# Class-token chain moved to an earlier place, and from PSUM bank 1 to bank 3, in a vision tower kernel

## Chip, cores and metric

The kernel runs on one core of a Trainium2 chip. The metric is the device time of one execution in microseconds (us); the change is judged by the ratio of the two kernels' times on the same chip.

## The reference

Four stages, in float32. Shortened:

```
pe   = conv(x, conv_w, 14x14 patches)            # 64 images, 6x6 patches, 256 channels
red  = mean of each 3x3 window; win = its 9 patches
q    = ln(red) @ wq;  k, v = ln(win) @ wkv       # attention of a window's mean on its 9 patches
lo   = red + softmax(q.k / 16) v @ proj + b      # 4 windows per image
cls  = class_emb
gq   = ln(cls) @ ga_wq                           # one vector, the same for all images
gatt = softmax(gq . (ln(lo) @ ga_wk) / 16)       # class token attends to the 4 windows
out  = [lo @ mod, cls + gatt (ln(lo) @ ga_wv) @ gproj]
h    = [cls_tok, out]                            # 6 tokens per image
h    = h + attention(ln(h)) @ Wp                 # 16 heads, causal, with a bias
h    = h + moe(ln(h))                            # 8 experts, each token takes 2
```

The class query `gq` depends on weights alone and meets the images only in `gatt`.

## The kernel before

The engines run programs written out by hand; what stands earlier in an engine's program runs earlier, and semaphores tie the engines together. The patches come in six groups of three tiles (conv0 to conv17). A group goes through: loading; a split into a high part (ScalarE, `patches_hi`) and a low part (VectorE for groups 0 to 2, GpSimd for 3 to 5: `patches_lo`, L1083 and L1086); 45 matmuls (`conv`, L429) on TensorE; a copy to `pe_rows` (ScalarE L804); moments (VectorE `group_moments`: L1197, L1201, and L1204, which writes `veps`); 1/sqrt (GpSimd `reciprocal_root`, L1054); transposes into banks 2 and 3 (`turn_group`, L453); their split (ScalarE L845, VectorE `turned_lo`, L1317), which drains the two banks; and 54 matmuls for keys and values (`keys_values`, L506). Groups 0 to 2 make the first window tile, 3 to 5 the second.

Per window tile there follow `window_mean` (moments of the mean on VectorE, 1/sqrt on GpSimd, `normalise` L1211 on VectorE), the transpose redT (L453) and the query q (L486) on TensorE; then on VectorE `window_scores(wt, k)` (L1237 and L1239, for group k of the tile), the softmax (last step L1254, `pn`), and products with the values on VectorE and GpSimd (L355 and L360), which `tail_agg` (L549, agg0 and agg1) sums and transposes on TensorE. Then come the class token's attention (it reads `u`), the token attention and the experts (L754, L767), each as a chain from engine to engine or bound by TensorE.

The class chain turns the class row and the token row (`crow`, 2 partitions) into the keys' side of the class query, `u`:

- VectorE moments of `crow`, GpSimd `reciprocal_root("class")`, VectorE `normalise` L1211
- TensorE `class_column`, 2 transposes (L515); VectorE L1362, L1363, L1365 make `tokT` and `clsT`
- TensorE `class_query` (L523); VectorE L1372, L1374 make `gqblk`
- TensorE `class_keys` (L533); VectorE L1381 makes `u`. L1383 then spreads `tokT` for the token attention

`FILLS` lists, per PSUM bank, the order in which it is filled. A fill may start (`wait_free`) only when every earlier entry of its bank's list has been drained. `LNS` gives the order of the moments on VectorE, and of the 1/sqrt on GpSimd, which wait for each other by counts.

Of the kernel before, what the change touches and what calls it, by code (L numbers as in the profile page):

```python
# [21 lines left out]
P = 128  # L22
# [79 lines left out]
CONV_BANK = [*range(GT)] + [(i + 1) % 2 for i in range(GT, TILES)]  # L102
FILLS = [
    [f"conv{i}" for i in range(TILES) if CONV_BANK[i] == 0] + ["agg0", "agg1", "lo1", "in0", "in1", "in2", "wp1"],
    [f"conv{i}" for i in range(TILES) if CONV_BANK[i] == 1] + ["clsT", "gq", "u", "proj0", "proj1", "mod1", "in0", "in1", "in2"],
    [f"conv{i}" for i in range(TILES) if CONV_BANK[i] == 2] + ["turn0", "turn1", "turn2", "redT0", "turn3", "turn4", "turn5", "redT1", "poolT0", "poolT1", "wp0", "mid1"],
    ["turn0", "turn1", "turn2", "q0", "turn3", "turn4", "turn5", "q1", "lo0", "qkv1", "mid0"],
    [f"kv{i}" for i in range(0, TILES, KV_BANKS)] + ["qkv_cls", "gvT", "qkv_pool", "router"],
    [f"kv{i}" for i in range(1, TILES, KV_BANKS)] + ["gscore", "ctx0", "ctx2", "mid2"],
    ["bv"] + [f"kv{i}" for i in range(2, TILES, KV_BANKS)] + ["mod0", "grep", "ctx1"],  # L110
# [8 lines left out]
def tower_kernel(nc, xa, xb, conv_w, tok_w, att_w, consts, biases, rows, ffn_w, out):  # L119
    ctx = ExitStack()  # L120
    with ctx:
# [184 lines left out]
        def wait_free(eng, b, name):  # L306

            n = FILLS[b].index(name)
            if n:
                eng.wait_ge(drained[b], n)  # L310

        def wait_full(eng, b, name):

            eng.wait_ge(filled[b], FILLS[b].index(name) + 1)

        def wait_copied(eng, b, name):

            eng.wait_ge(drained[b], FILLS[b].index(name) + 1)
# [101 lines left out]
        def _(pe):  # L420
# [89 lines left out]
            def class_column():  # L510

                wait_normed(pe, "class")
                wait_free(pe, 1, "clsT")
                for c in range(CC):
                    mm = pe.transpose(bank[1][:, 2 * c:2 * c + 2], crow[0:2, c * P:(c + 1) * P], ident[0:2, 0:2])  # L515
                mm.then_inc(filled[1], 1)

            def class_query():
                pe.wait_ge(cls_step, 1)
                wait_free(pe, 1, "gq")  # L520
                for m in range(CC):
                    for c in range(CC):
                        mm = pe.matmul(bank[1][:, m:m + 1], gwq[:, c, m * P:(m + 1) * P], clsT[:, c:c + 1],  # L523
                                       start=(c == 0), stop=(c == CC - 1))
                mm.then_inc(filled[1], 1)

            def class_keys():

                pe.wait_ge(cls_step, 2)
                wait_free(pe, 1, "u")  # L530
                for m in range(CC):
                    for c in range(CC):
                        mm = pe.matmul(bank[1][:, m * HL:(m + 1) * HL], gwkT[:, c, m * P:(m + 1) * P], gqblk[:, c, :],  # L533
                                       start=(c == 0), stop=(c == CC - 1))
                mm.then_inc(filled[1], 1)

            def tail_agg(wt, pieces):

# [64 lines left out]
            pe.wait_ge(tok_rest_in, 16)  # L603
            class_query()
# [5 lines left out]
            keys_values(GT * 5)  # L610
            class_keys()
            keys_values(GT * 5 + 1)
            keys_values(GT * 5 + 2)
# [76 lines left out]

            wait_copied(pe, 2, "poolT1")
            wait_copied(pe, 1, "u")
# [352 lines left out]
        def _(pool):  # L1046
# [85 lines left out]
            with_proj_bias(0)  # L1132
            window_sum(4)
            reciprocal_root("conv4", GT)
            reciprocal_root("class", 1, 2)
            window_sum(5)
            reciprocal_root("conv5", GT)
            reciprocal_root("red1", 1)
# [53 lines left out]
        def _(dve):  # L1192
# [142 lines left out]
            for k, (_, n) in enumerate(KCH):  # L1335
# [24 lines left out]
            wait_full(dve, 1, "clsT")  # L1360
            both_rows = bank[1][:, 0:2 * CC].rearrange("p (c r) -> p r c", r=2)
            dve.tensor_copy(tokT[:, :], both_rows[:, 1, :])  # L1362
            dve.tensor_tensor(clsm[:, :], both_rows[:, 0, :], w_tok("gq_g"), ALU.mult).then_inc(drained[1], 1)  # L1363
            wait_copied(dve, 1, "clsT")
            dve.tensor_tensor(clsT[:, :], clsm[:, :], w_tok("gq_b"), ALU.add).then_inc(cls_step, 1)  # L1365
# [5 lines left out]
            wait_full(dve, 1, "gq")  # L1371
            dve.tensor_scalar(gqc[:, :], bank[1][:, 0:CC], C ** -0.5, None, ALU.mult).then_inc(drained[1], 1)  # L1372
            wait_copied(dve, 1, "gq")
            dve.tensor_tensor(gqblk[:, :, :], const("headmask").rearrange("p (c h) -> p c h", c=CC),  # L1374
                              spread(gqc[:, :], 2, HL), ALU.mult).then_inc(cls_step, 1)
# [4 lines left out]
            wait_full(dve, 1, "u")  # L1380
            dve.tensor_copy(u[:, :, :].rearrange("p c h -> p (c h)"), bank[1][:, 0:CC * HL]).then_inc(drained[1], 1)  # L1381
# [281 lines left out]
```

## Time and profile before

| | us |
|---|---|
| median of 3 runs | 231.69 (230.04 to 232.41) |
| the profiled execution | 230.04 |
| its span, first to last instruction | 228.3 |
| TensorE busy | 202.4 (89%) |
| VectorE, ScalarE, GpSimd busy | 157.0, 101.3, 95.7 |
| mean granted TensorE clock | 0.993 |

The profiled execution is the fastest of the three runs; 1.7 us of it lie outside its span. PE is TensorE, PEld its weight loads, DVE VectorE, ACT ScalarE, POOL GpSimd, SP the engine that issues loads; a q behind an engine means its queue. In rows of a timeline the columns are start, duration, engine, line, operation, output and inputs, and in brackets how long the engine idled before it and what ended that. A row with x above 1 is several instructions. Records of TensorE overlap their neighbours by about 0.1 us.

### The profile page before, as it was taken

How to read it: one execution, taken by the hardware profiler on the slowest of the kernel's cores; microseconds unless marked ns; L12 is line 12 of the kernel's file. 1: busy time of each engine (PE TensorE's matmuls, PEld its weight loads, DVE VectorE, ACT ScalarE, POOL GpSimd, SP SyncE). 2: the span in 40 equal slices, each digit the busy share in tenths (PEclk: the TensorE clock that was granted, in tenths of full speed). 3: DMA queues.
4: the chain of work that ended last, by engine and by line, in shares of the span. 5: the costliest groups of instructions: out<-in, count | busy, mean ns of one | idle time of the engine just before them, and what ended most of it. 6: DMA issues, size and time to landing. Idle time of an engine off the chain costs nothing.

```text
span 228.3 us, 3936 instructions
## 1 busy us (share of the span) xinstructions
PE 202.4 (89%) x1332; PEld 186.4 (82%) x1332; DVE 157.0 (69%) x357; ACT 101.3 (44%) x225; POOL 95.7 (42%) x100
## 2 busy tenths in 40 slices
PE   1889979989999965878588889999999999999983
PEld 1888969877988845746376789999999999999983
DVE  2565880668388789477987599577856786867641
ACT  3665581825254633325221177283718371717120
POOL 0046099995236934355554314333333333333200
PEclk9999999999999998899999999999999999999999
DMA  6999920009400000000000004272534253400004
GB/s 219 342 384 372 317 95 3 3 17 364 173 0 1 3 0 0 0 0 0 1 3 0 0 3 157 120 279 38 239 97 179 41 235 82 194 0 0 3 0 69
DMA packets 4890, 23.01 MB, mean 101 GB/s; under 512 B 694, under 2 KB 2444, under 8 KB 3724
## 3 DMA queue, kind: packets, MB, share of 16 engines
q1 hardware_dynamic: 3960, 21.26, 26.8%
q10 hardware_dynamic: 916, 1.58, 2.0%
q8 instruction: 8, 0.13, 0.2%
q14 instruction: 6, 0.05, 0.1%
HBM read 22.44 MB, written 0.39 MB: 100 GB/s over the span
## 4 chain that ended last, share of the span: by engine, by line
PE 60%; DVE 13%; POOL 10%; issue 6%; ACT 4%; DMA 2%; SPq 2%; ACTq 0%; DVEq 0%; POOLq 0%
PE bank L754 25%; PE bank L767 15%; PE bank L506 5%; PE bank L429 4%; POOL split L1083 3%; POOL window L1068 3%; DMA raw<-xb 2%; PE bank L644 2%; DVE kv_rows L1237 2%; POOL rstd L1054 2%; PE bank L549 2%; PE bank L453 2%; DVE window L1211 2%; PE bank L653 1%; SPq L350 1%
## 5 line engine op out<-in xcount | busy, mean ns | idle before, releaser
L754 PE MATMUL bank<-split 128*128 128x322 f32 x384 | 59.2, 314 | 0.6 <-DVE vprod L1565 0.6
L754 PEld LDWEIGHTS bank<-split 128*128 128x128 f32 x384 | 57.6, 188 | 0.9 <-issue 0.9
L1182 POOL TENSOR_TENSOR split<-raw,split 128x256 fp32r<-128x256 f32 x32 | 29.0, 908 | 56.6 <-DVE split L1518 56.6
L767 PE MATMUL bank<-split 128*128 128x256 f32 x288 | 36.1, 283 | 0.6 <-DVE split L1571 0.6
L767 PEld LDWEIGHTS bank<-split 128*128 128x128 f32 x288 | 35.4, 192 | 0.8 <-DVE split L1571 0.8
L429 PE MATMUL bank<-split 128*128 128x256 f32 (+1 forms) x225 | 28.3, 284 | 1.8 <-POOL split L1086 1.2
L429 PEld LDWEIGHTS bank<-split 128*128 128x128 f32 (+1 forms) x225 | 27.5, 191 | 2.5 <-POOL split L1086 1.7
L506 PE MATMUL bank<-split 128*128 128x512 f32 x108 | 26.9, 399 | 0.0
L1021 ACT ACTIVATE vprod<-bank 128x322 f32<-128x322 f32 x32 | 13.9, 436 | 24.7 <-PE bank L754 24.6
L1565 DVE TENSOR_TENSOR vprod<-bank,vprod 128x322 f32<-128x322 f32 x32 | 15.7, 491 | 11.9 <-PE bank L754 8.3
L506 PEld LDWEIGHTS bank<-split 128*128 128x128 f32 x108 | 19.8, 188 | 3.9
L1513 DVE TENSOR_TENSOR split<-raw,split 128x512 fp32r<-128x512 f32 x29 | 20.7, 712 | 2.4 <-ACT split L891 2.3
L1029 ACT CAST split<-vprod 128x322 fp32r<-128x322 f32 x32 | 14.8, 463 | 16.3 <-DVE vprod L1565 16.2
L1054 POOL TENSOR_TENSOR rstd<-veps,mhalf 128x1 f32<-128x1 f32 (+2 forms) x17 | 11.3, 670 | 25.4 <-DVE veps L1204 25.2
L891 ACT CAST split<-raw 128x512 fp32r<-128x512 f32 x32 | 19.5, 614 | 2.6 <-DMA raw<-ffn_w 2.6
L1197 DVE BATCH_NORM_STATS2 stats<-pe_rows 128x6 f32<-128x256 f32 x24 | 9.0, 417 | 14.6 <-ACT pe_rows L804 14.4
L1557 DVE SCALAR_TENSOR_TENSOR pe_rows<-bank,wgt,pe_rows 128x256 f32<-128x256 f32 x24 | 11.2, 479 | 11.1 <-PE bank L767 11.1
L1571 DVE TENSOR_TENSOR split<-vprod,split 128x322 fp32r<-128x322 f32 x32 | 15.9, 497 | 1.4 <-ACT split L1029 1.4
L865 ACT ACTIVATE kv_rows<-bank,rstd 128x512 f32<-128x512 f32 x18 | 12.0, 691 | 8.4 <-PE bank L506 8.4
L1068 POOL TENSOR_TENSOR window<-window,pe_rows 128x256 f32<-128x256 f32 x14 | 11.7, 836 | 9.2 <-ACT pe_rows L804 8.1
L804 ACT COPY pe_rows<-bank 128x256 f32<-128x256 f32 x18 | 6.5, 374 | 19.0 <-PE bank L429 18.1
L444 PE MATMUL bank<-split 128*128 128x256 f32 (+1 forms) x45 | 8.2, 356 | 5.3 <-ACT split L818 5.3
(165 smaller groups left out, 287.4 us busy)
## 6 DMA issues: line engine op xcount, KB each, us to landing
raw<-ffn_w SPq DMA_DIRECT2D x8, 1536.0 KB, 6.5
raw<-xa SPq DMA_DIRECT2D x5, 768.0 KB
tok<-tok_w SPq DMA_DIRECT2D x1, 1536.0 KB, 12.9
tok<-tok_w SPq DMA_DIRECT2D x1, 776.0 KB, 6.7
raw<-xa ACTq DMA_DIRECT2D x1, 576.0 KB, 5.4
raw<-xb SPq DMA_DIRECT2D x6, 96.0 KB
att<-att_w SPq DMA_DIRECT2D x1, 488.0 KB, 14.4
raw<-conv_w SPq DMA_DIRECT2D x1, 384.0 KB, 5.9
```

The source lines that it names most:

```text
L429: mm = pe.matmul(bank[b][:, 0:C], xs[0:n, g % 2, px, a:a + P], cws[0:n, pw, k, :], start=(k == 0 and m == 0), stop=(k == len(KCH) - 1 and ...
L506: mm = pe.matmul(bank[b][:, :], lns[:, g % 2, px, a:a + P], wkvs[:, pw, aw:aw + 2 * C], start=(c == 0 and m == 0), stop=(c == CC - 1 and m ...
L754: mm = pe.matmul(bank[b][:, 0:NCOL], aws[:, q, pw, a:a + P], ms[:, px, c, FIRST:ROWS], start=(c == 0 and m == 0), stop=(c == CC - 1 and m ...
L767: mm = pe.matmul(bank[b][:, 0:C], hids[:, px, s * FQ + q, a:a + P], bws[:, s, pw, q * C:(q + 1) * C], start=(q == 0 and m == 0), stop=(q = ...
L891: act.copy(aws[:, q, HI, :], a_raw[:, slot, q, :]).then_inc(a_hi, 1)
L1029: act.copy(hids[:, HI, s * FQ + q, FIRST:ROWS], hidf[:, q % 2, :]).then_inc(hid_hi, 1)
L1054: pool.tensor_tensor(rstd[0:parts, k, 0:n], veps[0:parts, k, 0:n], mhalf[0:parts, 0:n], ALU.pow).then_inc(rstd_done, 1)
L1068: pool.tensor_tensor(redsum[:, wt, :], pe_rows[:, wt, 0, :] if n == 1 else redsum[:, wt, :], pe_rows[:, wt, n, :], ALU.add).then_inc(sum_s ...
L1182: pool.tensor_tensor(bws[:, s, LO, q * C:(q + 1) * C], b_raw[:, s, q, :], bws[:, s, HI, q * C:(q + 1) * C].bitcast(F32), ALU.subtract).the ...
L1513: dve.tensor_tensor(aws[:, q, LO, :], a_raw[:, slot, q, :], aws[:, q, HI, :].bitcast(F32), ALU.subtract).then_inc(a_split, 1)
L1565: dve.tensor_tensor(hidf[:, q % 2, :], bank[5 + q % 2][:, 0:NCOL], sg[:, q % 2, :], ALU.mult).then_inc(hid_done, 1)
L1571: dve.tensor_tensor(hids[:, LO, s * FQ + q, FIRST:ROWS], hidf[:, q % 2, :], hids[:, HI, s * FQ + q, FIRST:ROWS].bitcast(F32), ALU.subtract ...
```

## The change

Nothing is computed differently. The class chain's steps stand earlier on each engine, and its three fills use bank 3 in place of bank 1:

- moments and `normalise` of `crow` on VectorE: between the moments of groups 1 and 2 (they were in and behind those of group 4). GpSimd's 1/sqrt: right ahead of `patches_lo(3)` (it was behind that of conv4).
- `class_column`: on TensorE between keys and values of group 0 and conv group 3 (was behind turn 4); `clsT` on VectorE behind `turned_lo(1)`.
- `class_query`: between keys and values of group 1 and conv12 (was behind turn 5); `gqblk` on VectorE behind `window_mean(0)`.
- `class_keys`: between keys and values of group 2 and conv group 5 (was inside keys and values of group 5); `u` on VectorE ahead of the moments of group 5.

```diff
-LNS = ["conv0", "conv1", "conv2", "conv3", "red0", "conv4", "class", "conv5", "red1",
+LNS = ["conv0", "conv1", "class", "conv2", "conv3", "red0", "conv4", "conv5", "red1",
...
-    [conv.. bank 1] + ["clsT", "gq", "u", "proj0", "proj1", "mod1", "in0", "in1", "in2"],
+    [conv.. bank 1] + ["proj0", "proj1", "mod1", "in0", "in1", "in2"],
...
-    ["turn0", "turn1", "turn2", "q0", "turn3", "turn4", "turn5", "q1", "lo0", "qkv1", "mid0"],
+    ["turn0", "turn1", "clsT", "turn2", "gq", "q0", "turn3", "u", "turn4", "turn5", "q1", "lo0", "qkv1", "mid0"],
...
     pool.tensor_tensor(base[:, :], base[:, :], gpb[:, :], ALU.add).then_inc(base_done, 1)
+    reciprocal_root("class", 1, 2)
     patches_lo(3)
...
     group_moments(1)
+    dve.wait_ge(con_in, 32)
+    moments("class", [crow[0:2, :]], 2)
+    normalise("class", [crow[0:2, :]], [crow[0:2, :]], 2)
     group_moments(2)
     turned_lo(1)
+    wait_full(dve, 3, "clsT")
...
     group_moments(3)
     turned_lo(2)
     window_mean(0)
+    wait_full(dve, 3, "gq")
...
     keys_values_group(0)
+    class_column()
     conv_group(3)
     turn_group(2)
     keys_values_group(1)
+    pe.wait_ge(tok_rest_in, 16)
+    class_query()
     conv(GT * 4)
...
     keys_values_group(2)
+    class_keys()
     conv_group(5)
     turn_group(4)
-    class_column()
     keys_values_group(3)
```

VectorE's program about the moments of group 2, before (`pe_rows` are a group's rows, `bank` are the turned rows):

```order
L1204 TENSOR_SCALAR veps<-mv 128x3
L1197 BN_STATS stats<-pe_rows 128x6 x3
L1201 BN_AGGR mv<-stats 128x2 x3
L1204 TENSOR_SCALAR veps<-mv 128x3
L1317 TENSOR_TENSOR split<-bank,split 128x384 x2
```

The same place in the change:

```order
L1202 TENSOR_SCALAR veps<-mv 128x3
L1195 BN_STATS stats<-crow 2x6
L1199 BN_AGGR mv<-stats 2x2
L1202 TENSOR_SCALAR veps<-mv 2x1
L1209 TENSOR_SCALAR crow<-crow,mv,rstd 2x256
L1195 BN_STATS stats<-pe_rows 128x6 x3
L1199 BN_AGGR mv<-stats 128x2 x3
L1202 TENSOR_SCALAR veps<-mv 128x3
L1315 TENSOR_TENSOR split<-bank,split 128x384 x2
L1350 COPY tokT<-bank 128x2
```

Four class instructions now stand between the moments of group 1 and those of group 2, ahead of `turned_lo(1)`.

TensorE's program between the keys and values of group 0 and conv group 3, the piece of the difference:

```order
 L506 MATMUL bank6<-split 128x512 x5
+L515 MATMUL bank3<-con,crow 128x2 [waits drained3,normed_done]
+L515 MATMUL bank3<-con,crow 128x2
 L429 MATMUL bank0<-split 128x256 [waits drained0,x_split_pool]
 L429 MATMUL bank0<-split 128x256 x14
```

The two transposes of the class row now stand ahead of all of conv group 3, and wait for `normed_done` and for bank 3.

GpSimd's program at the same time, in the change (L1121 is the sum for `base`, before at L1123):

```order
L1121 TENSOR_TENSOR base<-base,gpb 128x256
L1052 TENSOR_TENSOR rstd<-veps,mhalf 2x1
L1081 TENSOR_TENSOR split<-raw,split 128x1536
L1084 TENSOR_TENSOR split<-raw,split 76x384
```

The second of these rows is new there; before, the large subtraction followed the sum at once.

## Rows read from the trace of the kernel before

**Rows 1.** The page, part 4: the chain that ended last, by engine.
```profile
PE 60%; DVE 13%; POOL 10%; issue 6%; ACT 4%; DMA 2%; SPq 2%; ACTq 0%; DVEq 0%; POOLq 0%
```
**Rows 2.** The chain in order of time (start, us, what), 28 to 34 us.
```profile
28.12 0.87 POOL rstd L1054
...
29.70 3.47 POOL split L1083
...
33.25 1.00 POOL split L1086
```
**Rows 3.** Timeline of TensorE, 28 to 50 us.
```profile
28.71 4.34 PE L506 MATMUL bank<-split 128*128 128x512 f32 x18
34.30 5.65 PE L429 MATMUL bank<-split 128*128 128x256 f32 x45 [1.25 <-POOL split L1086]
...
49.29 0.44 PE L453 MATMUL bank<-con,window 128*128 128x128 f32 x2 [0.96 <-DVE window L1211]
```
**Rows 4.** Timeline of VectorE, 28 to 58 us.
```profile
29.09 1.08 DVE L1197 BATCH_NORM_STATS2 stats<-pe_rows 128x6 f32<-128x256 f32 x3 [1.05 <-ACT pe_rows L804]
...
30.55 2.64 DVE L1204 TENSOR_SCALAR veps<-mv 128x3 f32<-128x3 f32 x1
33.11 1.01 DVE L1317 TENSOR_TENSOR split<-bank,split 128x384 fp32r<-128x384 f32 x2
...
45.68 3.56 DVE L1211 TENSOR_SCALAR window<-window,mv,rstd 128x256 f32<-128x256 f32 x1 [1.29 <-POOL rstd L1054]
...
53.61 0.41 DVE L1197 BATCH_NORM_STATS2 stats<-crow 2x6 f32<-2x256 f32 x1
...
57.09 0.39 DVE L1211 TENSOR_SCALAR crow<-crow,mv,rstd 2x256 f32<-2x256 f32 x1
```
**Rows 5.** The chain in order of time, 63 to 73 us.
```profile
63.58 0.21 PE bank L515 x2
...
68.76 0.79 PE bank L523 x8
...
72.46 0.42 PE bank L453 x2
```
**Rows 6.** Timeline of VectorE, 71 to 82 us.
```profile
71.61 0.23 DVE L1254 TENSOR_TENSOR pn<-pr,srec 128x72 f32<-128x72 f32 x1
...
75.84 2.53 DVE L1237 TENSOR_TENSOR kv_rows<-kv_rows,window 128x768 f32<-128x768 f32 x1 [1.53 <-ACT window L854]
...
79.28 1.63 DVE L1237 TENSOR_TENSOR kv_rows<-kv_rows,window 128x768 f32<-128x768 f32 x1
...
81.89 0.30 DVE L1383 COPY tok<-tokT 128x256 f32<-128x256 f32 x1
```
**Rows 7.** Timeline of GpSimd, 75 to 88 us.
```profile
75.73 1.83 POOL L360 TENSOR_TENSOR vprod<-vprod 128x768 f32<-128x768 f32 x1
77.64 2.45 POOL L360 TENSOR_TENSOR vprod<-vprod 128x768 f32<-128x768 f32 x1
80.06 1.99 POOL L1144 TENSOR_TENSOR split<-raw,split 128x512 fp32r<-128x512 f32 x1
...
85.89 2.25 POOL L355 TENSOR_TENSOR vprod<-kv_rows,pn 128x768 f32<-128x768 f32 x1 [3.85 <-DVE pn L1254]
```
**Rows 8.** Timeline of TensorE, 80 to 114 us.
```profile
80.24 1.58 PE L549 MATMUL bank<-con,vprod 128*128 128x128 f32 x12
...
83.50 0.92 PE L628 MATMUL bank<-att,tok 128*128 128x224 f32 x4
88.29 4.54 PE L549 MATMUL bank<-con,vprod 128*128 128x128 f32 x24 [3.87 <-POOL vprod L355]
...
113.22 0.44 PE L453 MATMUL bank<-con,pe_rows 128*128 128x128 f32 x2 [2.18 <-DVE pe_rows L1211]
```
**Rows 9.** TensorE by stretches: stretch, us, busy (instructions), granted clock, DMA share, GB/s.
```profile
88.00:92.00 4.00, 3.71 (x21) 0.64 0.00 0
...
109.00:113.00 4.00, 2.04 (x10) 1.00 0.01 2
```

More of the change, by code:

```diff
@@ L104 @@
     [f"conv{i}" for i in range(TILES) if CONV_BANK[i] == 0] + ["agg0", "agg1", "lo1", "in0", "in1", "in2", "wp1"],
-    [f"conv{i}" for i in range(TILES) if CONV_BANK[i] == 1] + ["clsT", "gq", "u", "proj0", "proj1", "mod1", "in0", "in1", "in2"],
+    [f"conv{i}" for i in range(TILES) if CONV_BANK[i] == 1] + ["proj0", "proj1", "mod1", "in0", "in1", "in2"],
     [f"conv{i}" for i in range(TILES) if CONV_BANK[i] == 2] + ["turn0", "turn1", "turn2", "redT0", "turn3", "turn4", "turn5", "redT1", "poolT0", "poolT1", "wp0", "mid1"],
-    ["turn0", "turn1", "turn2", "q0", "turn3", "turn4", "turn5", "q1", "lo0", "qkv1", "mid0"],
+    ["turn0", "turn1", "clsT", "turn2", "gq", "q0", "turn3", "u", "turn4", "turn5", "q1", "lo0", "qkv1", "mid0"],
     [f"kv{i}" for i in range(0, TILES, KV_BANKS)] + ["qkv_cls", "gvT", "qkv_pool", "router"],
@@ L512, in class_column @@
                 wait_normed(pe, "class")
-                wait_free(pe, 1, "clsT")
+                wait_free(pe, 3, "clsT")
                 for c in range(CC):
-                    mm = pe.transpose(bank[1][:, 2 * c:2 * c + 2], crow[0:2, c * P:(c + 1) * P], ident[0:2, 0:2])
-                mm.then_inc(filled[1], 1)
+                    mm = pe.transpose(bank[3][:, 2 * c:2 * c + 2], crow[0:2, c * P:(c + 1) * P], ident[0:2, 0:2])
+                mm.then_inc(filled[3], 1)
             def class_query():
                 pe.wait_ge(cls_step, 1)
-                wait_free(pe, 1, "gq")
+                wait_free(pe, 3, "gq")
                 for m in range(CC):
                     for c in range(CC):
-                        mm = pe.matmul(bank[1][:, m:m + 1], gwq[:, c, m * P:(m + 1) * P], clsT[:, c:c + 1],
+                        mm = pe.matmul(bank[3][:, m:m + 1], gwq[:, c, m * P:(m + 1) * P], clsT[:, c:c + 1],
                                        start=(c == 0), stop=(c == CC - 1))
-                mm.then_inc(filled[1], 1)
+                mm.then_inc(filled[3], 1)
             def class_keys():
                 pe.wait_ge(cls_step, 2)
-                wait_free(pe, 1, "u")
+                wait_free(pe, 3, "u")
                 for m in range(CC):
                     for c in range(CC):
-                        mm = pe.matmul(bank[1][:, m * HL:(m + 1) * HL], gwkT[:, c, m * P:(m + 1) * P], gqblk[:, c, :],
+                        mm = pe.matmul(bank[3][:, m * HL:(m + 1) * HL], gwkT[:, c, m * P:(m + 1) * P], gqblk[:, c, :],
                                        start=(c == 0), stop=(c == CC - 1))
-                mm.then_inc(filled[1], 1)
+                mm.then_inc(filled[3], 1)
             def tail_agg(wt, pieces):
@@ L609, in _ @@
             window_query(1)
[L610 to L613, printed above, removed]
+            keys_values_group(5)
             def turn_in(j):
@@ L692, in _ @@
             wait_copied(pe, 2, "poolT1")
-            wait_copied(pe, 1, "u")
+            wait_copied(pe, 3, "u")
             wait_free(pe, 5, "gscore")
@@ L1134, in _ @@
             reciprocal_root("conv4", GT)
-            reciprocal_root("class", 1, 2)
             window_sum(5)
@@ L1343, in _ @@
             group_moments(1)
+            dve.wait_ge(con_in, 32)
+            moments("class", [crow[0:2, :]], 2)
+            normalise("class", [crow[0:2, :]], [crow[0:2, :]], 2)
             group_moments(2)
             turned_lo(1)
+            wait_full(dve, 3, "clsT")
+            both_rows = bank[3][:, 0:2 * CC].rearrange("p (c r) -> p r c", r=2)
+            dve.tensor_copy(tokT[:, :], both_rows[:, 1, :])
+            dve.tensor_tensor(clsm[:, :], both_rows[:, 0, :], w_tok("gq_g"), ALU.mult).then_inc(drained[3], 1)
+            wait_copied(dve, 3, "clsT")
+            dve.tensor_tensor(clsT[:, :], clsm[:, :], w_tok("gq_b"), ALU.add).then_inc(cls_step, 1)
             group_moments(3)
@@ L1349, in _ @@
             window_mean(0)
+            wait_full(dve, 3, "gq")
+            dve.tensor_scalar(gqc[:, :], bank[3][:, 0:CC], C ** -0.5, None, ALU.mult).then_inc(drained[3], 1)
+            wait_copied(dve, 3, "gq")
+            dve.tensor_tensor(gqblk[:, :, :], const("headmask").rearrange("p (c h) -> p c h", c=CC),
+                              spread(gqc[:, :], 2, HL), ALU.mult).then_inc(cls_step, 1)
             group_moments(4)
-            dve.wait_ge(con_in, 32)
-            moments("class", [crow[0:2, :]], 2)
             turned_lo(3)
             window_scores(0, 0)
-            normalise("class", [crow[0:2, :]], [crow[0:2, :]], 2)
             window_scores(0, 1)
+            wait_full(dve, 3, "u")
+            dve.tensor_copy(u[:, :, :].rearrange("p c h -> p (c h)"), bank[3][:, 0:CC * HL]).then_inc(drained[3], 1)
             group_moments(5)
             turned_lo(4)
[L1360 to L1365, printed above, removed]
             window_scores(0, 2)
@@ L1370, in _ @@
             turned_lo(5)
[L1371 to L1375, printed above, removed]
             dve.wait_ge(soft_step, SOFT)
@@ L1379, in _ @@
             window_scores(1, 1)
-            wait_full(dve, 1, "u")
-            dve.tensor_copy(u[:, :, :].rearrange("p c h -> p (c h)"), bank[1][:, 0:CC * HL]).then_inc(drained[1], 1)
             wait_full(dve, 3, "q1")
```

2 lines of the change are left out of this document (removed).

## Prediction

> **What bounds the kernel now.** I read the page's chain first [rows 1]: TensorE holds 60% of the span, VectorE 13%, GpSimd 10%. So most of the time is TensorE's, and what counts is where it waits for the other two. The chain in order of time and the timelines show three such places ahead of the experts. (a) Conv group 3 waits 1.25 us for GpSimd, whose queue from 28.12 to 34.25 is 1/sqrt, `base`, then the low part of group 3 (3.47 and 1.00 us) [rows 2, 3]. (b) The transpose redT0 waits 0.96 us for VectorE's L1211 [rows 3]. (c) agg1 waits 3.87 us for GpSimd's L355 [rows 8], which waits for the second tile's softmax; this follows from VectorE's scores, which start when q1 comes at about 75.8 [rows 6, 7]. From 49.29 to 72.46 TensorE works without a stop, so a delay put in at the first two places goes through to q1.
>
> **A hold between VectorE and GpSimd decides this change.** L1204 handles 3 numbers per partition and takes 2.64 us at 30.55; it ends at 33.19, when GpSimd's L1083 ends at 33.17 [rows 2, 4]. L1211 on 128x256 takes 3.56 us at 45.68, where GpSimd had just started the L1083 of group 5; the same line on `crow`, with GpSimd idle, takes 0.39 [rows 4]. L1237 takes 2.53 and 1.63 us beside the two L360 [rows 6, 7]. L1317, which reads a PSUM bank, takes its plain 1.01 us for two beside L1086 [rows 2, 4]. So an instruction of VectorE whose operands all lie in SBUF stands still until GpSimd's current one ends, and then finishes in 0.02 to 0.8 us.
>
> 2. *1/sqrt of the class ahead of `patches_lo(3)`.* One more L1054 on GpSimd, at most the 0.87 of the 128x3 one [rows 2]; I take 0.55 for one number. GpSimd's L1083 starts at about 30.2 instead of 29.7, and the low part of group 3 is ready at 34.8 instead of 34.25.
>
> 3. *`normalise` of the class.* Its 1/sqrt and the L1083 behind it are neighbours in GpSimd's queue, exactly as for red0, where L1211 lost the race by 0.1 us. So L1211 on `crow` starts at 30.3 and stands until L1083 ends at 33.7: 3.5 us where 0.39 are its own. Behind it in VectorE's queue are the moments of group 2 (1.08 + 0.35 us), `veps` (held a little by GpSimd's next sum, to 35.6) and `turned_lo(1)` (1.01): it ends at 36.5, where it ended at 34.1.
>
> 4. *`class_column` on TensorE.* It waits for the class row (33.85), and, since clsT follows turn1 in bank 3, for `turned_lo(1)`: 36.5. With 0.21 us for itself [rows 5], conv group 3 starts at 36.75 instead of 34.30: **+2.45 us**. All of TensorE's, ScalarE's and later VectorE's work is queued behind this. GpSimd's own half us is covered by it.
>
> 5. *`class_query` ahead of conv12.* 0.79 us [rows 5]. The wait for redT0 (0.96) goes, as L1211 of red0 comes only 1.5 us later (VectorE's moments of group 3 move by 2.45, GpSimd catches up 0.9 of it) and TensorE 3.2 later. At redT0: 2.45 + 0.79 - 0.96 = +2.28.
>
> 6. *`class_keys` ahead of conv group 5*: another 0.79, at +3.07. *What goes*: class_column's 0.21 and class_query's 0.79 between 63 and 70 us [rows 5]. At redT1, and so at q1: +2.07. The moved steps' waits (gqblk, bank 3 of turn 3) are over by a microsecond or more. The class_keys taken out of the keys and values of group 5 give nothing, as VectorE is still on earlier scores then.
>
> 7. *Second tile's scores.* q1 is copied at 75.75 + 2.07 = 77.8. The first tile's softmax, which releases GpSimd, moves by 3.07 less 0.43 of class instructions that are gone from ahead of it: pn ends at 71.84 + 2.64 = 74.5 [rows 6], and GpSimd's two L355 and two L360 come 2.6 us later or more. The two L1237 are still each held by an L360: chain of 0.95 (L1239) and 0.8 (rest of a held L1237) gives GpSimd's second L360 from 81.8 to 83.5, VectorE's second L1239 to 82.7. Then L1383, all in SBUF. Either it is held to 83.6, so that GpSimd's L1144 (1.1 us without a hold) goes first and the last L1237 ends at 85.6 instead of 83.06: **+2.5**. Or a copy is not held and the L1237 ends at 84.3: **+1.2**. Before it took 0.30 us and ended 0.14 after L1144 did [rows 6, 7], as held ones do, so I take +2.5, at 0.6 to 0.4. The 0.1 of `u` is in both.
>
> **TensorE's clock adds or takes a term.** Before, TensorE idled 3.87 us ahead of agg1, and the granted clock then was 0.64 of full in 88 to 92 us, stretches of it at the lower of the two levels (1.2 GHz); the 24 products of agg1 took 4.54 us [rows 8, 9]. Twelve alike (agg0) took 1.58 [rows 8] at 2.4 GHz, so 24 cost 3.16 and this fall is worth 1.4 us. A wait of 2.18 us ahead of 113.22 brought none [rows 8, 9]. The change makes a new idle stretch, 33.05 to 36.55, 3.5 us long, nearer to the 3.87: a fall in conv group 3, +1.4, at 0.55. And agg0 with what follows moves by 3.4 (it waits for the second L360), so the stretch ahead of agg1 shrinks from 3.87 to 3.0 (or 1.8): the old fall stays, or goes for -1.4, half and half.
>
> Sum for the likeliest case: +2.5, one of the two falls there: **+2.5 us**, 230.04 + 2.5 = 232.5 for an execution like the profiled one. That one is the fastest of three, 1.65 below the median, so on the median's scale it is 231.69 + 2.5 = **234.2**. Behind agg1 every chain is serial, and no instruction of it changes: the shift passes to the end.
>
> **Rivals.**
>
> - *Both falls*: +3.9, 235.6 (0.14). *No fall*: +1.1, 232.8 (0.12).
> - *L1383 is not held*: -0.1, +1.2 or +2.6 by the falls; 231.6, 232.9, 234.3 (0.08, 0.17, 0.09).
> - *VectorE wins the race, or a 2-partition instruction is not held* (the other side: no slower). Against it: rows 4 show GpSimd first. Then `crow` is done by 30.7, `turned_lo(1)` ends at 35.0 at most (`veps` is still held by L1083), conv group 3 starts at 35.3 at most, +1.0, redT0 at +0.5 to +1.0, q1 at +0.3 to +0.8; no new idle stretch. With step 7 that is -0.1 to +1.2, less 1.4 if the late fall goes: about 0, 231.7. It decides for itself if the class `normalise` reads under 0.5 us. 0.12.
> - *The last scores miss GpSimd.* The holds in the two L1237 cost 1.6 + 0.7 = 2.3 us now. If q1 came after both L360 had ended (past 82.4), VectorE would run free; it is due at 77.8, so 0.03.
>
> **How the numbers follow.** A held L1211 has 0.85, a held L1383 0.6 of that; with the falls this leaves the forecast 0.25, the largest of the cases, and 0.34 with the near one at +2.6. Two runs of this kernel differ by up to 1%, about 2.3 us, which is what a measurement can tell from no change. The forecast lies on that border, half of its chance (0.17) goes to each side, both falls (0.14) go to slower, and 0.06 more of the cases between; the rest is within 1%, but for 0.07 of the lowest cases with scatter. So slower 0.37, same 0.56, faster 0.07. Range: from no lost race and no fall (-1.5: 230.2) to both falls (+3.9) with the tail of the runs' scatter: 230.2 to 236.2.
>
> **What would show it.** Right: L1211 on `crow` takes 3 us or more beside an L1083; L515's first record waits for L1317 and starts near 36.5; no wait for L1211 at redT0; both L1237 of the second tile at 1.5 us or more; the clock of 37 to 42 us below 1.00 or not. Wrong: a short L1211 on `crow`; conv group 3 still waiting for L1086; a wait ahead of class_query or class_keys, which would mean that bank 3 or gqblk is late and cost more than I have.

## The result, and the profile after

The change makes the kernel slower: 234.76 us median of 20 runs against 231.33 of 20, which is 3.4 us, and the ratio is 1.0174 (95% interval 1.0147 to 1.0200), which is 4.0 us. The ratio and its interval, here and below, leave out the slow runs, those over 1.5% above the fastest of their kernel: six of the 20 before and one of the 20 after, so that it stands above the ratio of the medians. The profiled execution took 234.87 us, with a span of 233.1. The forecast was +2.5 us (234.2), with +3.9 (235.6) for the case in which TensorE's clock falls twice. The trace shows the second case, with both falls and +3.90 us up to agg1; the median lies between the two forecasts.

Both kernels' executions differ in how often the clock falls, and the mean granted clock of an execution tells it. At a mean of 0.985 the median is 230.3 us before (15 executions, from the runs beside the experiments) and 233.5 after (7); at 0.978 it is 231.6 (17) and 234.5 (17). Executions at 0.993 exist only before (10, at 229.3 us). So at an equal clock the change costs 2.9 to 3.2 us, and its best executions have one fall more than the best of before.

The page after, part 2 (the granted clock in 40 slices) and part 4 (the chain by engine):

```profile
PEclk9999997999999998899999859999999999999999
...
PE 64%; DVE 13%; issue 9%; POOL 4%; ACT 4%; DMA 2%; SPq 2%; ACTq 0%; DVEq 0%; POOLq 0%
```

GpSimd's share of the chain fell from 10% [rows 1] to 4%: conv group 3 no longer waits for its subtraction, and redT0 no longer waits for L1211 behind one. The slice with a 7 (35 to 41 us) is new.

Timeline of GpSimd after, 28 to 33 us, and then of VectorE, 29 to 36 us:

```profile
28.79 0.55 POOL L1052 TENSOR_TENSOR rstd<-veps,mhalf 2x1 f32<-2x1 f32 x1
29.32 3.49 POOL L1081 TENSOR_TENSOR split<-raw,split 128x1536 fp32r<-128x1536 f32 x1
32.88 0.99 POOL L1084 TENSOR_TENSOR split<-raw,split 76x384 fp32r<-76x384 f32 x1
```
```profile
29.37 3.58 DVE L1209 TENSOR_SCALAR crow<-crow,mv,rstd 2x256 f32<-2x256 f32 x1 [1.50 <-POOL rstd L1052]
32.88 1.06 DVE L1195 BATCH_NORM_STATS2 stats<-pe_rows 128x6 f32<-128x256 f32 x3
...
34.50 1.01 DVE L1315 TENSOR_TENSOR split<-bank,split 128x384 fp32r<-128x384 f32 x2
```

The normalise of two partitions (L1209, before L1211) loses by 0.05 us to the large subtraction (L1081) and stands until it ends, 3.58 us where [rows 4] has 0.39. The moments of group 2 and `turned_lo(1)` (L1315) come behind it. Timeline of TensorE after, 35 to 92 us:

```profile
35.65 0.25 PE L515 MATMUL bank<-con,crow 2*128 2x2 f32 x2 [3.46 <-DVE split L1315]
35.85 7.11 PE L429 MATMUL bank<-split 128*128 128x256 f32 x45
...
52.04 0.38 PE L453 MATMUL bank<-con,window 128*128 128x128 f32 x2
...
75.60 0.41 PE L453 MATMUL bank<-con,window 128*128 128x128 f32 x2 [0.91 <-DVE split L1315]
...
91.32 4.41 PE L549 MATMUL bank<-con,vprod 128*128 128x128 f32 x24 [3.86 <-POOL vprod L355]
```

TensorE waits 3.46 us for bank 3 ahead of class_column, where it waited 1.25 for GpSimd [rows 3]. The class row itself was ready at 32.95 (29.37 + 3.58), and `turned_lo(1)`, which drains the bank, ended at 35.51: the last 2.6 us of the wait are for the bank. Conv group 3 then takes 7.11 us for the same 45 products (5.65 in [rows 3]). The wait at redT0 is gone, redT1 has a new one of 0.91 us, and the wait ahead of agg1 is what it was (3.86 us; 3.87 in [rows 8]). The granted clock of TensorE after, by stretches:

```profile
36.00:40.00 4.00, 4.00 (x22) 0.57 0.00 0
...
91.00:95.00 4.00, 3.68 (x19) 0.57 0.02 4
132.00:136.00 4.00, 4.00 (x16) 0.50 0.00 0
```

The third fall, at 132 us, is in this execution of the change and not in the profiled one of before; it is one of those that come and go.

The whole trace after lies 0.87 us early, since the first loads landed sooner. So places are counted below from the start of GpSimd's 1/sqrt of conv1 (28.12 us before, 27.25 after), the last common event ahead of the change. Counted so, redT0 moved from 21.17 to 24.79 (+3.62), redT1 from 44.34 to 48.35 (+4.01) and agg1 from 60.17 to 64.07 (**+3.90**): that is as much as the 3.4 to 4.0 us of the whole time, so nothing more need be lost behind agg1 (run 9 comes back to this).

### The profile page after: what moved, and what is told of

It reads as the page before. It is cut to its first block, busy times and chain, and to the rows that moved or that the text cites. A ratio compares the mean times of both kernels' runs of the same rounds, so it can differ in the third digit from the quotient of the medians.

```text
span 233.1 us, 3936 instructions
## 1 busy us (share of the span) xinstructions
PE 205.5 (88%) x1332; PEld 190.2 (82%) x1332; DVE 158.8 (68%) x357; ACT 101.4 (44%) x225; POOL 95.6 (41%) x100
## 4 chain that ended last, share of the span: by engine, by line
PE 64%; DVE 13%; issue 9%; POOL 4%; ACT 4%; DMA 2%; SPq 2%; ACTq 0%; DVEq 0%; POOLq 0%
PE bank L752 26%; PE bank L765 14%; PE bank L429 9%; PE bank L506 4%; PE bank L642 2%; DVE kv_rows L1235 2%; DMA raw<-xb 2%; POOL rstd L1052 2%; PE bank L549 2%; DVE stats L1195 2%; PE bank L651 1%; POOL window L1066 1%; SPq L350 1%; PE bank L453 1%; PE bank L672 1%
## 5 line engine op out<-in xcount | busy, mean ns | idle before, releaser
L752 PE MATMUL bank<-split 128*128 128x322 f32 x384 | 60.8, 320 | 0.0
L752 PEld LDWEIGHTS bank<-split 128*128 128x128 f32 x384 | 59.5, 195 | 0.0
L765 PEld LDWEIGHTS bank<-split 128*128 128x128 f32 x288 | 35.4, 192 | 0.8 <-DVE split L1570 0.8
L429 PE MATMUL bank<-split 128*128 128x256 f32 (+1 forms) x225 | 29.9, 294 | 0.7 <-DVE split L1294 0.7
L429 PEld LDWEIGHTS bank<-split 128*128 128x128 f32 (+1 forms) x225 | 28.8, 201 | 0.8 <-DVE split L1294 0.8
L506 PEld LDWEIGHTS bank<-split 128*128 128x128 f32 x108 | 19.8, 188 | 3.9
L1512 DVE TENSOR_TENSOR split<-raw,split 128x512 fp32r<-128x512 f32 x29 | 20.1, 692 | 2.2 <-ACT split L889 2.1
L1195 DVE BATCH_NORM_STATS2 stats<-pe_rows 128x6 f32<-128x256 f32 x24 | 9.0, 415 | 15.2 <-ACT pe_rows L802 15.0
L444 PE MATMUL bank<-split 128*128 128x256 f32 (+1 forms) x45 | 7.8, 342 | 4.7 <-ACT split L816 4.7
```

What stands on the lines that cost most here:

```text
L429: mm = pe.matmul(bank[b][:, 0:C], xs[0:n, g % 2, px, a:a + P], cws[0:n, pw, k, :], start=(k == 0 and m == 0), stop=(k == len(KCH) - 1 and ...
L506: mm = pe.matmul(bank[b][:, :], lns[:, g % 2, px, a:a + P], wkvs[:, pw, aw:aw + 2 * C], start=(c == 0 and m == 0), stop=(c == CC - 1 and m ...
L752: mm = pe.matmul(bank[b][:, 0:NCOL], aws[:, q, pw, a:a + P], ms[:, px, c, FIRST:ROWS], start=(c == 0 and m == 0), stop=(c == CC - 1 and m ...
L765: mm = pe.matmul(bank[b][:, 0:C], hids[:, px, s * FQ + q, a:a + P], bws[:, s, pw, q * C:(q + 1) * C], start=(q == 0 and m == 0), stop=(q = ...
L1512: dve.tensor_tensor(aws[:, q, LO, :], a_raw[:, slot, q, :], aws[:, q, HI, :].bitcast(F32), ALU.subtract).then_inc(a_split, 1)
```

## Experiments

Each was profiled once and timed beside the kernel before, whose own median was 232.40 us beside runs 1 to 4, 231.53 beside 5 to 8 and 231.35 beside 9 and 10 (three chips). So a median of the table is compared with these, and not with that of another group. The median, the ratio, and the places counted as above:

| kernel | redT0 | redT1 | agg1 | agg1 against before | median us | ratio (95%) |
|---|---|---|---|---|---|---|
| before | 21.17 | 44.34 | 60.17 | | 231.33 | |
| the change | 24.79 | 48.35 | 64.07 | +3.90 | 234.76 | 1.0174 (1.0147 to 1.0200) |
| e1_root_first | 24.79 | 48.35 | 64.08 | +3.91 | 234.80 | 1.0218 (1.0190 to 1.0247) |
| e2_column_late | 21.86 | 45.42 | 61.15 | +0.98 | 233.52 | 1.0155 (1.0098 to 1.0212) |
| e3_norm_only | 21.64 | 44.81 | 60.65 | +0.48 | 232.17 | 1.0048 (1.0002 to 1.0093) |
| e4_fill_early | 23.34 | 46.89 | 62.62 | +2.45 | 233.85 | 1.0174 (1.0138 to 1.0209) |
| e5_norm_behind | 21.81 | 45.37 | 61.09 | +0.92 | 233.00 | 1.0093 (1.0054 to 1.0132) |
| e6_fill_agg1 | 21.18 | 44.35 | 60.18 | +0.01 | 230.45 | 0.9987 (0.9956 to 1.0018) |
| e7_turned_first | 26.14 | 49.00 | 66.11 | +5.94 | 235.24 | 1.0185 (1.0120 to 1.0250) |
| e8_fill_both | 21.18 | 44.33 | 60.16 | -0.01 | 229.28 | 0.9941 (0.9902 to 0.9979) |
| e9_change_filled | 23.34 | 46.89 | 62.63 | +2.46 | 231.61 | 1.0036 (0.9998 to 1.0075) |
| e10_fill_more | 21.15 | 44.30 | 60.11 | -0.06 | 229.52 | 0.9943 (0.9907 to 0.9979) |

The profiled executions of runs 6 and 8 had more falls behind agg1 than most of their others; only their places up to agg1 are compared. The places repeat within 0.06 us from chip to chip as long as the clock does the same; the ratios hold the falls behind agg1 too, which scatter. So I read mechanisms from the places, and whole effects from the ratios.

**1. The 1/sqrt one step earlier (a miss).**

```diff
             reciprocal_root("conv1", GT)
+            reciprocal_root("class", 1, 2)
             pool.wait_ge(bias_in, 64)
             pool.wait_ge(init_done, 3)
             pool.tensor_tensor(base[:, :], base[:, :], gpb[:, :], ALU.add).then_inc(base_done, 1)
-            reciprocal_root("class", 1, 2)
             patches_lo(3)
```

> The changed kernel, with GpSimd's 1/sqrt of the class one step earlier, ahead of the sum for base instead of right ahead of patches_lo(3). Theory (the lost race for GpSimd's current instruction holds the class normalise for 3.5 us, and class_column behind it delays conv group 3): the normalise falls from 3.58 us to under 1.0 us (it can only be held by the 0.74 us sum), TensorE's wait ahead of class_column falls from 3.46 to about 1.9 us (turned_lo(1) then waits for veps, held to the end of the large subtraction), the clock does not fall in conv group 3 (5.65 us instead of 7.11), and the time is 2.5 to 3.5 us below the changed kernel's, ratio to before 1.000 to 1.006. Rival (the bank 3 order or the added steps on TensorE cost the time, not the hold): ratio stays at 1.013 to 1.018.

Nothing moved. Timeline of VectorE, then of GpSimd, 29 to 34 us:

```profile
29.57 4.27 DVE L1209 TENSOR_SCALAR crow<-crow,mv,rstd 2x256 f32<-2x256 f32 x1 [0.80 <-POOL rstd L1052]
```
```profile
29.51 0.73 POOL L1122 TENSOR_TENSOR base<-base,gpb 128x256 f32<-128x256 f32 x1
30.21 3.49 POOL L1081 TENSOR_TENSOR split<-raw,split 128x1536 fp32r<-128x1536 f32 x1
```

The ratio is 1.0218, where 1.000 to 1.006 was expected. The normalise now lost to the sum, and when the sum ended at 30.24 the subtraction, recorded from 30.21, went on ahead of it: 4.27 us. I had taken it that a held instruction starts when GpSimd's current one ends. In the change it did, where 0.07 us lie between GpSimd's two records (32.81 and 32.88); here there is no such gap, but that the gap decides is not shown. The theory is neither shown nor refuted by this run, as the hold was not taken away.

**2. class_column behind conv group 3.**

```diff
             keys_values_group(0)
-            class_column()
             conv_group(3)
+            class_column()
             turn_group(2)
```

> The changed kernel, with class_column on TensorE behind conv group 3 instead of ahead of it. VectorE and GpSimd keep their order, so the normalise of the class row is still held for 3.5 us. Theory (the hold costs only because conv group 3 is queued behind class_column): conv group 3 waits for GpSimd's subtraction as before, about 1.8 us, its 45 products take 5.65 us at full clock, turn 2 in bank 3 waits some 0.5 us more for clsT's drain, and the ratio to before is 1.000 to 1.008. Rival (VectorE's 3.5 us themselves are on the path): ratio above 1.012.

VectorE's normalise is held as in the change, but conv group 3 waits for GpSimd only. Timeline of VectorE, then of TensorE, 29 to 40 us:

```profile
29.74 3.58 DVE L1209 TENSOR_SCALAR crow<-crow,mv,rstd 2x256 f32<-2x256 f32 x1 [1.50 <-POOL rstd L1052]
```
```profile
34.30 5.66 PE L429 MATMUL bank<-split 128*128 128x256 f32 x45 [1.74 <-POOL split L1084]
39.89 0.28 PE L515 MATMUL bank<-con,crow 2*128 2x2 f32 x2
```

In this stretch the clock stays up, redT0 is at +0.69 and agg1 at +0.98: 2.9 of the 3.9 us are gone. So up to agg1 the hold costs through the queue on TensorE, not by itself. The ratio does not say so: 1.0155 is above the 1.000 to 1.008 expected and in the rival's range. Three of its six executions had a mean clock of 0.971, the one at 0.985 took 231.82 us (before 230.3), and the medians are 1.1 us apart. That the rest of the ratio is falls behind agg1 is likely and not shown.

**3. The normalise early, all else as before.**

```diff
 (in the kernel before, with LNS and GpSimd's order of the change)
+            reciprocal_root("class", 1, 2)
             patches_lo(3)
...
             group_moments(1)
+            dve.wait_ge(con_in, 32)
+            moments("class", [crow[0:2, :]], 2)
+            normalise("class", [crow[0:2, :]], [crow[0:2, :]], 2)
             group_moments(2)
```

> The kernel before, with only the moments, the 1/sqrt and the normalise of the class row moved to where the change has them; TensorE's program and the banks are as before. Theory: the normalise is held for 3.5 us here too, but turned_lo(1) ends at about 36.5 us, ahead of turn 2 at 40, so nothing waits for it; the low part of group 3 comes 0.55 us later on GpSimd, which delays conv group 3 and redT0 by as much. Ratio 1.000 to 1.004. Rival (the hold by itself costs): ratio 1.01 or more.

Timeline of VectorE, then of TensorE, 29 to 40 us:

```profile
29.98 3.58 DVE L1211 TENSOR_SCALAR crow<-crow,mv,rstd 2x256 f32<-2x256 f32 x1 [1.50 <-POOL rstd L1054]
```
```profile
34.54 5.66 PE L429 MATMUL bank<-split 128*128 128x256 f32 x45 [1.74 <-POOL split L1086]
```

The same hold, and +0.48 at agg1: GpSimd's 0.55 us for one more 1/sqrt, which goes through conv group 3 and redT0. The ratio of 1.0048 (1.0002 to 1.0093) is a little above the 1.000 to 1.004 expected, and its interval ends below the rival's 1.01. The same execution shows something of the clock, in the timeline of TensorE, 72 to 95 us:

```profile
88.52 3.32 PE L549 MATMUL bank<-con,vprod 128*128 128x128 f32 x24 [3.88 <-POOL vprod L355]
```

TensorE idled 3.88 us ahead of agg1, as it did in the kernel before, and this time the clock did not fall there: the 24 products took 3.32 us instead of 4.54 [rows 8].

**4. The change with TensorE kept at work ahead of class_column.**

```diff
             keys_values_group(0)
+            for _ in range(6):
+                pe.matmul(bank[7][:, 0:C], ident, wq[:, 0, :], start=True, stop=True)
             class_column()
```

> The changed kernel, with six products of 128x256 into the idle bank 7 on TensorE between the keys and values of group 0 and class_column, whose results nobody reads. Theory (the idle stretch lowers the clock in conv group 3, worth 1.4 us): the products lie in the wait, the granted clock stays at 1.00 through conv group 3, which takes 5.65 us instead of 7.11, and the time is 1.4 us below the changed kernel's, ratio to before 1.009 to 1.013. Rival (the clock fall is a matter of chance or is made up later at redT0): no difference from the changed kernel, 1.015 to 1.018.

Timeline of TensorE, 32 to 42 us (L589 are the added products):

```profile
32.38 2.75 PE L589 MATMUL bank<-tok,con 128*128 128x256 f32 x12
36.01 0.25 PE L515 MATMUL bank<-con,crow 2*128 2x2 f32 x2 [0.87 <-DVE split L1317]
36.19 5.65 PE L429 MATMUL bank<-split 128*128 128x256 f32 x45
```

class_column starts where it did, conv group 3 takes 5.65 us, and agg1 is at +2.45, 1.45 us sooner than in the change. That is the early fall's price. The ratio did not show it: 1.0174 is the change's own, in the range of the rival (1.015 to 1.018) and above the 1.009 to 1.013 expected. In the profiled execution agg1 took 5.46 us, against 4.41 in the change, so that 1.05 of the 1.45 us were lost again at once, and the clock fell a second time between 112 and 124 us. Whether other executions lose it the same way this run does not tell; run 9 fills these waits too.

**5. The normalise behind turned_lo(1).**

```diff
             moments("class", [crow[0:2, :]], 2)
-            normalise("class", [crow[0:2, :]], [crow[0:2, :]], 2)
             group_moments(2)
             turned_lo(1)
+            normalise("class", [crow[0:2, :]], [crow[0:2, :]], 2)
```

> The changed kernel, with VectorE's normalise of the class row behind turned_lo(1) instead of ahead of the moments of group 2; all else as in the change. Theory (what costs is that turned_lo(1) stands behind an instruction that waits for GpSimd): turned_lo(1) ends about 34.1 us as before, the normalise finds GpSimd's short sums and is held for under 2 us, TensorE's wait ahead of class_column falls from 3.46 to 2 us or a little more, the clock stays at 1.00 through conv group 3, and agg1 comes 2 to 3 us sooner than in the changed kernel; ratio to before 1.000 to 1.010. Rival (VectorE waits for any gap in GpSimd's queue, so the normalise is held until the sums are over, near 37 us): conv group 3 starts no sooner than in the change and the ratio stays above 1.013.

Timeline of VectorE, then of TensorE, 33 to 40 us:

```profile
33.01 1.01 DVE L1315 TENSOR_TENSOR split<-bank,split 128x384 fp32r<-128x384 f32 x2
33.94 0.39 DVE L1209 TENSOR_SCALAR crow<-crow,mv,rstd 2x256 f32<-2x256 f32 x1
```
```profile
34.39 0.28 PE L515 MATMUL bank<-con,crow 2*128 2x2 f32 x2 [1.94 <-DVE crow L1209]
34.60 5.64 PE L429 MATMUL bank<-split 128*128 128x256 f32 x45
```

The normalise takes its own 0.39 us, TensorE waits 1.94 instead of 3.46, the clock stays up, and agg1 is at +0.92. Three microseconds of the change's 3.9 up to agg1 hang on the place of this one instruction, 1.45 of them by the clock (run 4). Median 233.00 (of seven; the one at clock 0.993 took 230.32, against 229.3 before), ratio 1.0093, within the 1.000 to 1.010 expected.

**6. Before, with TensorE kept at work ahead of agg1.**

```diff
             qkv("qkv_cls")
+            wait_copied(pe, 6, "kv14")
+            keep_clock(6, 7)
             tail_agg(1, (*range(2 * GT, NW), *range(GT)))
```

> The kernel before, with seven products of 128x256 into the idle bank 6 on TensorE between the token query and agg1, whose results nobody reads. Theory (the idle stretch ahead of agg1 lowers the clock, worth 1.4 us): agg1 takes 3.2 us, at full clock, and the time is 1.0 to 1.4 us below before, ratio 0.993 to 0.997. Rival (the clock falls somewhere in the serial stretch from 88 to 130 us in any case, and the fillers only move it): agg1 is faster, but the mean granted clock and the ratio stay, 0.998 to 1.002.

Timeline of TensorE, 84 to 93 us (L674 are the added products):

```profile
84.76 3.19 PE L674 MATMUL bank<-att,con 128*128 128x256 f32 x14
88.80 3.32 PE L549 MATMUL bank<-con,vprod 128*128 128x128 f32 x24 [0.85 <-POOL vprod L355]
```

agg1 takes 3.32 us instead of 4.54 [rows 8]. The ratio is 0.9987 (0.9956 to 1.0018), the rival's value and not the 0.993 to 0.997 expected, though the median is 1.1 us lower than that of before beside it. In the profiled execution the clock fell between 112 and 124 us instead. Over all executions the clock was higher, though: nine of 12 have a mean of 0.985 or more, against nine of 24 before. So agg1's fall goes, and not each time for another; the ratio alone does not tell how often.

**7. turned_lo(5) ahead of the softmax's end, in the change.**

```diff
             window_mean(1)
-            window_weights(0)
             turned_lo(5)
+            window_weights(0)
```

> The changed kernel, with VectorE's turned_lo(5) ahead of the last three steps of the first tile's softmax instead of behind them. It tests a wait that the prediction lacked: redT1 fills bank 2 behind turn 5 and waited 0.91 us for turned_lo(5). Theory: that wait falls under 0.3 us and q1 comes 0.7 us sooner; GpSimd's value products start 1.0 us later, so the second L360 runs longer past q1, and the copy of the token columns or the last scores are held by it: agg1 between 0.5 us sooner and 1.5 us later than in the changed kernel. Rival (q1 sets agg1): agg1 0.7 us sooner, ratio 1.014.

redT1 waits 0.22 us instead of 0.91, so it was turned_lo(5) that held it. From redT0 to redT1 it is 22.86 us instead of 23.56, from redT1 to agg1 17.11 instead of 15.72: 0.7 us won, 1.4 lost. In this execution the early fall was longer too (conv group 3 8.38 us instead of 7.11), which is the rest of the +5.94; without it agg1 comes 0.7 to 0.8 us later than in the change, inside what was expected. Timeline of VectorE, then of GpSimd, 81 to 89 us:

```profile
85.83 0.91 DVE L1382 COPY tok<-tokT 128x256 f32<-128x256 f32 x1
86.66 2.02 DVE L1235 TENSOR_TENSOR kv_rows<-kv_rows,window 128x768 f32<-128x768 f32 x1
```
```profile
81.67 4.91 POOL L360 TENSOR_TENSOR vprod<-vprod 128x768 f32<-128x768 f32 x2
86.55 1.32 POOL L1142 TENSOR_TENSOR split<-raw,split 128x512 fp32r<-128x512 f32 x1
```

The copy (before L1383) is held to the end of the second L360, and the last scores behind it by L1142: the case "L1383 is held" of the prediction, which the change itself does not have.

**8. Before, kept at work in both long waits.**

```diff
 (as 6, and)
-            keep_clock(6, 4)
+            keep_clock(6, 8)
             turn_in(2)
```

> The kernel before with the same seven products ahead of agg1, and four more (eight instead of four) into bank 6 ahead of the transpose of the third token tile, where TensorE idled 2.18 us. Theory (idle stretches bring the falls, each about 1.2 us): mean granted clock above 0.99 in most runs and ratio 0.985 to 0.995. Rival (falls in the serial stretch come from the many short waits, not from the long ones): clock and ratio as with the fillers ahead of agg1 alone.

Ratio 0.9941 (0.9902 to 0.9979), median 229.28: faster than both kernels, against before by 1.4 us by the ratio and 2.3 by the medians. Eight of 12 executions have a mean clock of 0.99 or more, and the four with no fall at all took 228.0 to 229.3 us. So the long waits bring a part of the falls, and filling them pays. That filling both pays more than filling the one of run 6 is likely (the medians are 1.2 us apart, on one chip), but the intervals of the two ratios overlap.

**9. The change with all fillers.**

> The changed kernel with all three sets of unread products that earlier runs tried apart: six ahead of class_column, seven ahead of agg1, four more ahead of the third token tile. Theory (the change costs 2.45 us in waits and work up to agg1, and the rest of its loss is TensorE's clock): the time is 2.4 us above that of the kernel before with the same late fillers, 231.6 us or a ratio to before of 1.003 to 1.008, agg1 starts 2.45 us later than before, counted from the 1/sqrt of conv1, and takes 3.2 us. Rival (the change also costs something behind agg1): ratio over 1.012.

It is the change with the edits of 4, 6 and 8. Timeline of TensorE, 33 to 42 us:

```profile
36.67 0.25 PE L515 MATMUL bank<-con,crow 2*128 2x2 f32 x2 [0.88 <-DVE split L1319]
36.86 5.66 PE L429 MATMUL bank<-split 128*128 128x256 f32 x45
```

231.61 us, ratio 1.0036 (0.9998 to 1.0075), agg1 at +2.46. Against run 8, the same late fillers on the kernel before, on another chip, it is 2.33 us slower (the scatter of the two sets of 12 leaves 1.0 to 3.6, at 95%). Where the clock did not fall at all (mean 1.00) the medians are 231.0 (five executions) and 229.0 (four), 2.0 apart. The change itself has no execution above 0.985 in 37, so the stretch ahead of class_column, once filled, no longer brings its fall in these five. So nothing that these runs can tell is lost behind agg1, and with the clock out of the way the change costs 2.0 to 2.5 us.

**10. Before, with short fillers as well.** The edit is that of run 8, and `keep_clock(1, 1)` ahead of each `out_proj` and of the first `router`.

> The kernel before with the fillers ahead of agg1 and of the third token tile, and one more product of 128x256 into bank 1 ahead of each of the three output projections and of the first router product, into waits of 0.35 to 0.79 us. Theory (short waits bring the falls that are left): mean granted clock 1.00 in nearly all runs and ratio 0.988 to 0.992. Rival (the product of about 0.5 us is as long as the waits and delays the chain): no faster than without, 0.994 or more.

229.52 us, ratio 0.9943: no faster than run 8, where 0.988 to 0.992 was expected. The clock is at 0.99 or more in all 12 executions (8 of 12 in run 8), which suggests that the short waits have a part in the falls that are left, but what the clock gives is not seen in the median. The rival's reason for it, that the products delay the chain, does not hold in the trace. Timeline of TensorE here, then in run 8, 112 to 128 us (L653 are the three output projections, L667 the router):

```profile
113.01 0.44 PE L453 MATMUL bank<-con,pe_rows 128*128 128x128 f32 x2 [0.45 <-DVE pe_rows L1217]
...
116.08 0.60 PE L674 MATMUL bank<-att,con 128*128 128x256 f32 x2
116.81 1.13 PE L653 MATMUL bank<-att,pe_rows 128*128 128x256 f32 x4
```
```profile
112.86 0.44 PE L453 MATMUL bank<-con,pe_rows 128*128 128x128 f32 x2 [0.45 <-DVE pe_rows L1213]
...
116.66 1.13 PE L653 MATMUL bank<-att,pe_rows 128*128 128x256 f32 x4 [0.57 <-ACT pe_rows L974]
```

Counted from the transpose, the first projection starts at 3.80 us in both, and the other two and the router, at 7.68, 10.91 and 13.27, stand as equal. So the added products cost nothing there, and why run 10 is no faster stays open.

## Why the prediction was right and where not

- **The hold** (steps 3 and 4, the heart of it): right. L1209 on `crow` took 3.58 us (3.5 was forecast), conv group 3 started at +2.42 counted from conv1's 1/sqrt (35.85 - 27.25 against 34.30 - 28.12; forecast 2.45). Runs 2 and 5 show both halves: with class_column behind conv group 3, or with the normalise where nothing holds it, 2.9 to 3.0 us are gone. A third part was not tried by itself: class_column waits for `turned_lo(1)` only because clsT moved to bank 3 behind turn1, and that is the last 2.6 of its 3.46 us. No run put it into another bank, which VectorE would have to drain as well, so the bank's share of the loss is open. Two things the prediction said of the hold were too simple. Where VectorE gets in: run 1. And which instructions are held: by its words every one with all operands in SBUF, but L1195 on `pe_rows` took its plain 1.06 us at 32.88, beside L1084 from 32.88 to 33.87.
- **Steps 1 and 2**: right. Nothing for the moments; GpSimd's 1/sqrt 0.55 us; alone it costs 0.48 (run 3).
- **Step 5, redT0 at +2.28**: measured 2.17 with the clock up (run 4), and no wait for VectorE there, as forecast.
- **Step 6, redT1 at +2.07**: missed a wait. With the clock up it is +2.55 (run 4: 46.89 - 44.34). redT1 fills bank 2 behind turn 5 and needs `turned_lo(5)`; VectorE's shift of 2.6, worked out in step 7, made that late, while TensorE was due sooner. The prediction went through the waits of the moved steps only, and not through those of the steps they were moved past. Run 7 shows the wait and its price.
- **Step 7, +2.5 at agg1**: the sum is right (2.45 with the clock up, run 4), its composition is not. I had +2.07 and 0.4 more from a held L1383, since q1 would come 0.6 us sooner against GpSimd. The wait at redT1 put q1 back to where it was against GpSimd, so the holds stayed as they were. Timeline of VectorE after, 79 to 86 us; beside it stands [rows 6] with 2.53 and 1.63:

```profile
78.99 2.46 DVE L1235 TENSOR_TENSOR kv_rows<-kv_rows,window 128x768 f32<-128x768 f32 x1 [1.63 <-ACT window L852]
...
82.36 1.60 DVE L1235 TENSOR_TENSOR kv_rows<-kv_rows,window 128x768 f32<-128x768 f32 x1
...
84.86 0.37 DVE L1382 COPY tok<-tokT 128x256 f32<-128x256 f32 x1
85.15 0.95 DVE L1235 TENSOR_TENSOR kv_rows<-kv_rows,window 128x768 f32<-128x768 f32 x1
```

  Two errors of half a microsecond cancel, which is luck; the rule of the hold was applied rightly (run 7 has the case), to a wrong time.
- **TensorE's clock**: one term failed here. The new stretch of 3.46 us did bring a fall, 1.45 us (run 4; forecast 1.4, at 0.55). But the late one was to go or stay half and half, as agg0 was due at +3.4 and the stretch ahead of agg1 would shrink to 3.0. agg0 moved by 2.45 like everything else (run 4: 54.57 against 52.12), the stretch stayed at 3.86 and the fall with it. This follows from step 7's composition. With the stretch unchanged the fall is still not certain, as run 3 shows. Its size was put at 1.4 us; against the 3.32 us of run 6 it was 1.2. So the case "both falls" came, forecast at +3.9, 235.6 and a chance of 0.14; measured are +3.90 at agg1, 4.0 by the ratio and 3.4 by the medians. That the median of 234.76 lies only 0.6 us from the forecast of 234.2 is in part luck: the forecast had one fall up to agg1 where the trace has two, and before has itself more falls in many executions than in the profiled one.
- **The chances**: by the prediction's own border of 1% the change is slower, by 1.7% (1.5% between the medians). It had given that 0.37, and 0.56 to a difference within 1%.
- **The rivals**: "VectorE wins the race" was wrong for the change; run 5, where the normalise meets no large subtraction, comes nearest to it: +0.92 at agg1, inside its -0.1 to +1.2.

Left open: the falls behind agg1. They come in some executions of every kernel, and I cannot say that the change has as many of them as before. Run 9 against run 8 gives no sign that it adds anything there (2.33 us against 2.46 at agg1), but only to within 1.3 us.

## What to carry to other kernels

Work that is off the path is not free to move early: count what stands behind it in each queue, and above all what one waiting instruction puts ahead of forty-five others. Look at what GpSimd does in the microsecond in which a VectorE instruction with all operands in SBUF is due; a 0.4 us step behind the start of a 3.5 us subtraction took 3.6 here. Moving that one instruction behind the next bank drain gave back 3.0 of the 3.9 us up to agg1, and filling TensorE's two longest waits with products nobody reads made the kernel before 0.6% faster (0.2 to 1.0%, run 8). When steps are moved, go through the waits of those they are moved past as well: the wait at redT1 was one of these.

## What the runs showed of the hardware

- A held VectorE instruction does not always start when GpSimd's current one ends. In run 1 it was passed over by the next, recorded from 0.03 us before the end of the first, and took 4.27 us. In the change the small product for `gqblk` took 1.55 us: it was due 0.18 us into a GpSimd subtraction of 1.00 us and ended 0.03 us after the instruction behind that one. In run 5 the normalise, due at 33.94 beside the end of a subtraction at 34.13, did get in (0.39 us). What decides between them is open.
- Not every VectorE instruction with its operands in SBUF is held. BN_STATS (L1195 above) and the reductions (L1239, 0.95 us at 78.41 in the trace before, beside a GpSimd L360) took their plain time; TENSOR_SCALAR, TENSOR_TENSOR and a COPY (0.91 us in run 7) were held.
- The granted clock after idle stretches: 3.45 to 3.46 us of idling ahead of conv group 3 was followed by TensorE at 1.2 GHz in all three profiled executions that have it (the change, runs 1 and 7), at a cost of 1.4 to 2.7 us (7.02, 7.11 and 8.38 against 5.65). The 3.86 to 3.88 us ahead of agg1 were followed by it in six of seven (before, the change, runs 1 to 5), at a cost of 1.1 to 2.1 us (4.41 to 5.46 against 3.32), and in run 3 by none. With 0.85 to 1.94 us of idling in the same places (runs 2 to 6) the clock stayed at 2.4 GHz, and in the trace before it did so behind the wait of 2.18 us that ends at 113.22 [rows 8], here by stretches:

```profile
113.00:117.00 4.00, 2.78 (x18) 1.00 0.01 4
```

  In the serial stretch behind agg1, with many short waits, falls come in some executions and not in others, each worth 1.0 to 1.3 us of the total by the medians at 0.993, 0.985 and 0.978 above.
